# Post-norm attention and expert layer: x on a second queue, expert loads after the last shift load, the first keys by batch, the expert layer written out

**Trace summary.** The page is one execution under the profiler, slowest core; times in us unless marked ns, Lnnn a source line. Parts: engine busy times, 40 slices in busy tenths (PEclk is TensorE's granted clock), DMA queues, the critical chain, the costliest instruction groups (busy, mean ns, idle before and its releaser), DMA issues. The chain is left out here.

```text
span 641.2 us, 9875 instructions
## 1 busy us (share of the span) xinstructions
PE 444.6 (69%) x3479; PEld 338.3 (53%) x3479; DVE 344.8 (54%) x904; ACT 271.4 (42%) x516; POOL 297.5 (46%) x342
## 2 busy tenths in 40 slices
PE   5445999939999999999997202789975493675000
PEld 2134676727776767777764101459964483575000
DVE  6244576825867768687872787934432242232015
ACT  2202666625666666666665810634331130222006
POOL 4492151720727244253000001578787887877730
PEclk9998999968999999999999555559996886879555
DMA  4558053580442616154000090023442442423353
GB/s 114 117 137 273 25 108 104 101 230 2 100 135 64 169 38 177 56 113 119 5 2 2 2 266 20 17 53 81 78 73 49 74 71 48 58 43 33 29 142 140
DMA packets 47547, 55.61 MB, mean 87 GB/s; under 512 B 14635, under 2 KB 37134, under 8 KB 46478
## 3 DMA queue, kind: packets, MB, share of 16 engines
q0 software_dynamic: 28544, 38.10, 28.4%
q1 hardware_dynamic: 18762, 16.84, 8.5%
q10 hardware_dynamic: 196, 0.08, 0.1%
HBM read 30.41 MB, written 24.25 MB: 85 GB/s over the span
## 5 line engine op out<-in xcount | busy, mean ns | idle before, releaser
L601 ACT ACTIVATE probs<-banks 128x512 f32<-128x512 f32 x256 | 147.3, 604 | 129.1 <-PE banks L752 125.7
L963 DVE TENSOR_REDUCE row_max<-banks 128x2 f32<-128x512 f32 x256 | 167.4, 686 | 41.5 <-PE banks L738 39.3
L738 PE MATMUL banks<-k_stack,q_stack 128*128 128x256 f32 x512 | 121.5, 324 | 14.6 <-DMA q_stack<-q_split 14.6
L752 PE MATMUL banks<-q_stack,k_stack 128*128 128x256 f32 x512 | 110.1, 297 | 22.0 <-DMA q_stack<-shift_t 20.2
L517 POOL DMA_INDIRECT summed<-v_ones,to_index x64 | 100.7, 1574 | 24.0 <-issue 20.9
L752 PEld LDWEIGHTS banks<-q_stack,k_stack 128*128 128x128 f32 x512 | 80.2, 194 | 31.5 <-DMA q_stack<-shift_t 22.4
L738 PEld LDWEIGHTS banks<-k_stack,q_stack 128*128 128x128 f32 x512 | 83.0, 203 | 24.2 <-issue 19.1
L425 POOL DMA_DIRECT2D q_stack<-q_split x64 | 35.0, 553 | 122.0 <-PE banks L752 97.4
L639 ACT ACTIVATE hT<-banks,b_cols 128x512 f32<-128x512 f32 x64 | 42.8, 688 | 107.9 <-PE banks L897 106.7
L503 POOL DMA_INDIRECT taken<-x_table,from_index x64 | 64.1, 1001 | 24.5 <-issue 23.9
L766 PE MATMUL banks<-probs,v_ones 128*32 128x256 f32 x1024 | 69.9, 391 | 0.5 <-ACT probs L601 0.5
(11 more groups left out here) (202 smaller groups left out, 668.5 us busy)
## 6 DMA issues: line engine op xcount, KB each, us to landing
k_stack<-k_split POOLq DMA_DIRECT2D x8, 1024.0 KB, 8.7
q_stack<-q_split POOLq DMA_DIRECT2D x64, 128.0 KB, 3.1
k_split<-k_hi POOLq DMA_DIRECT2D x16, 256.0 KB, 5.8
q_split<-q_hi POOLq DMA_DIRECT2D x16, 256.0 KB, 7.6
w_buf<-in_L_ffn_W SPq DMA_DIRECT2D x16, 256.0 KB, 3.2
x_table<-rows SPq DMA_DIRECT2D x1, 2176.0 KB, 14.6
k_split<-k_lo POOLq DMA_DIRECT2D x8, 256.0 KB, 10.2
q_split<-q_lo POOLq DMA_DIRECT2D x8, 256.0 KB, 10.4
```

Of the source, the lines that this page charges most:

```text
L601: s.activation(probs[:, NR * (m % 2) + r], ps_second[:, head % 2], ACT.Exp, scale=SCALE).then_inc(exp_done, 1)
L738: mm = t_.matmul(ps_first[:, u % 3, i * SEQ:(i + 1) * SEQ], q_stack[:, b % SLOTS, r, gg, i * P:(i + 1) * P], k_stack[:, ring, gg, side], s ...
L752: mm = t_.matmul(ps_second[:, u % 2, j * SEQ:(j + 1) * SEQ], k_stack[:, ring, gg, side, j * P:(j + 1) * P], q_stack[:, b % SLOTS, r, gg], ...
L963: v.tensor_reduce(row_max[:, m % NG, 2 * r:2 * r + 2], ps_first[:, u % 3].rearrange("p (i j) -> p i j", i=2), AX, ALU.max).then_inc(first_ ...
```

**Old kernel.**

- median of 3 runs: 644.04 us
- the profiled execution's own time: 642.92 us
- its span, first to last instruction: 641.2 us
- PE busy: 444.6 us (69%)
- DVE busy: 344.8 us (54%)
- POOL busy: 297.5 us (46%)
- ACT busy: 271.4 us (42%)
- mean granted clock of TensorE: 0.85 of full

**Task.**

```python
# attention, 16 heads of 8, keys and values from a latent of 32
q = x @ Wq + bq;  latent = x @ Wl + bl;  k = latent @ Wk + bk;  v = latent @ Wv + bv
attn = softmax(einsum('bihd,bjhd->bhij', q, k) * 8 ** -0.5)
x = layernorm(x + einsum('bhij,bjhd->bihd', attn, v).reshape(B, S, D) @ Wo + bo)
# experts choose tokens: 8 experts, each the 1024 tokens with its highest gate
S = sigmoid(xt @ Wg).T;  G, I = top_k(S, 1024)
hid = gelu(einsum('ekh,ehf->ekf', xt[I], W1) + b1)        # 128 -> 512, exact gelu
out = (einsum('ekf,efh->ekh', hid, W2) + b2) * G[..., None]
x = layernorm(x + zeros.at[I].add(out))
```

**Change tried.** What it does:

- x: the first four tiles as before; tiles 4 to 7 behind the constant blocks of ring 0; each of the six other pairs (256 KB) in a load of its own from ScalarE's queue, at steps 4, 36, 68, ... (`LOAD_X_AT`), one semaphore per pair.
- Expert loads: behind the last of the 64 shift loads.
- Constant blocks: one set of three writes per ring. Ring 0's stand where all stood; ring 1's follow the late loads. POOL waits for ring 0 only before its first key load, and for ring 1 before the key load of pair 1.
- First keys: for pair 0, one load per batch (512 KB in pieces of 1 KB), batch 0's keys and queries first, then batch 1's.
- Expert layer: no loops, registers, `passed` or copies of indices. The first layer is one product of unrounded float32 tiles per 128 hidden units; the rounding and cutting of weights and of gathered rows is gone. Each expert's scatter has a semaphore of its own. POOL gathers once table and indices are there, and waits for `sum_out` only before the first scatter.

```diff
@@ SP
+            def write_blocks(ring):
+                block_of = lambda split, first, last: split[ring, :, 0, first:last].rearrange("r d g s i -> r (d g s i)")
+                sp.dma_start(block_of(q_split, 0, DH), probs[0:NR * 2 * DH, 0:2]).then_inc(blocks_out[ring], 16)
+                sp.dma_start(block_of(k_split, 1, DH), probs[0:NR * 2 * (DH - 1), 0:2]).then_inc(blocks_out[ring], 16)
+                sp.dma_start(block_of(k_split, 0, 1), probs[0:NR * 2, 2:4]).then_inc(blocks_out[ring], 16)
             sp.wait_ge(zeros_set, 2)
-            sp.dma_start(block_of(q_split, 0, DH), probs[:, 0:2]).then_inc(blocks_out, 16)
-            sp.dma_start(block_of(k_split, 1, DH), probs[0:2 * NR * 2 * (DH - 1), 0:2]).then_inc(blocks_out, 16)
-            sp.dma_start(block_of(k_split, 0, 1), probs[0:2 * NR * 2, 2:4]).then_inc(blocks_out, 16)
+            write_blocks(0)
...
+            write_blocks(1)
             for m in range(BATCHES * NG):
                 load_shift(m)
-                if m == 0:
-                    sp.dma_start(rows[:, 8:, 0:D], x_tiled[:, 8:]).then_inc(x_in[2], 16)
-                elif m == EXPERTS_AT:
-                    for dst, src in expert_loads:
...
+            for dst, src in expert_loads:
+                sp.dma_start(dst, src).then_inc(experts_in, 16)
+            for side in range(2):
+                load_w1(side, side)
+                load_w2(side, side)
@@ POOL
-            pool.wait_ge(blocks_out, 16 * N_BLOCKS)
             split(0)
-            load_k(0)
+            pool.wait_ge(blocks_out[0], 16 * N_BLOCKS)
             for b in range(2):
+                pool.wait_ge(k_stored, 16 * TERMS)
+                g.dma_start(k_stack[:, 0, :, b].bitcast(F32),
+                            k_split[0, :, :, :, :, b].rearrange("r t d g i -> (r t d) g i")).then_inc(k_half_in[b], 16)
                 pool.wait_ge(padding_set, b + 1)
                 load_q(b)
...
             pool.wait_ge(found, 1)
             pool.wait_ge(table_out, 16)
+            gather(0)
+            gather(1)
+            pool.wait_ge(found, 2)
+            gather(2)
             pool.wait_ge(sum_out, 16)
...
+            for e in range(4, EXPERTS):
+                gather(e)
+                scatter(e - 2)
+            scatter(EXPERTS - 2)
+            scatter(EXPERTS - 1)
@@ ACT
             for step in range(STEPS):
+                p, k = divmod(step - LOAD_X_AT, PREP_STEPS)
+                if k == 0 and 2 <= p + 2 < PAIRS:
+                    act.dma_start(rows[:, 4 * p + 8:4 * p + 12, 0:D], x_tiled[:, 4 * p + 8:4 * p + 12]).then_inc(x_in[p + 2], 16)
...
-            act.wait_ge(second_full, ALL_HEADS)
-            round_w1(0, 0)
@@ PE
+                    if b < 2:
+                        pe.wait_ge(k_half_in[b], 16)
...
-                    t_.matmul(ps_up[:, f], w1_hi[:, side, cols], taken_hi[b][:], start=True, stop=False)
-                    t_.matmul(ps_up[:, f], w1_hi[:, side, cols], taken_lo[b][:], start=False, stop=False)
-                    t_.matmul(ps_up[:, f], w1_lo[:, side, cols], taken_hi[b][:],
-                              start=False, stop=True).then_inc(up_full, 1)
+                    t_.matmul(ps_up[:, f], w1_buf[:, e % 2, f * P:(f + 1) * P], taken_t[blk % 2], start=True,
+                              stop=True).then_inc(up_full, 1)
@@ DVE
-            cut_w1(0, 0)
...
-                v.tensor_copy(hi[:], ps_turn).then_inc(taken_hi_made, 1)
-                dve.wait_ge(taken_hi_made, 4 * n + blk + 1)
-                v.tensor_tensor(lo_[:], ps_turn, hi[:].bitcast(F32), ALU.subtract).then_inc(turned_copied, 1)
+                v.tensor_copy(taken_t[blk % 2], ps_turn).then_inc(turned_copied, 1)
```

302 lines of the change are left out of this document (106 added, 196 removed).

**Outcome.** Run time went down by 2.7%.

The changed kernel takes 625.05 us, the median of four runs (624.74 to 625.27), against 642.44 us for the kernel before beside it (four runs, 639.19 to 645.37): a ratio of 0.973, 95% interval 0.968 to 0.978. It was forecast at 622 us. The profiled execution took 624.74 us with a span of 623.0 us, 18.2 us less than the span before.

What follows compares the result with a forecast made beforehand. TensorE, waiting for shift loads behind bulk loads, was taken to pace attention, POOL's indirect DMAs the expert layer. Gains 8.2 + 11.8 + 1.9 + 0.6 + 0.2 less 1.0 and 0.7 gave 21.0 us: 642.92 to 622 us, range 615.5 to 631 us.

Steps and rivals of the forecast that it cites:

- x out of SP's queue: Attention: shift waits of 0.90 and 5.81 us and a slow restart go, 8.2 us gained; issues cost 1.0, new waits 0.7.
- TensorE works at half speed after a stop: Attention: 4.8 us of work after each stop is slow; two starts becoming one gives back 1.5 us.
- Expert loads: Attention: loads behind the last shift load remove the 10.90 us wait and its slow restart, 11.8 us gained.
- no wait above 1.5 us: Attention, sign of the forecast: TensorE waits for no shift load longer than 1.5 us.
- First product: Start of attention: split blocks and keys per batch bring it forward 1.9 us, between 1.5 lost and 3 gained.
- the third rival: Start: ring 1's blocks and early x slow the first stores by up to 4 us; 624 to 626 us, chance 15%.
- The rule named in the prediction: Constant blocks: engines follow a transfer's dimensions; with four rows for eight, each ring takes as long as both did together.
- DVE's cut 0.6 us, index 0.2 us: Between attention and first gather: dropping DVE's weight cut gains 0.6 us, dropping the index copy 0.2 us.
- Expert layer, nothing: Expert layer: POOL sets the pace, loops and `passed` get no price, TensorE's 10 us extra stays hidden; zero.
- the first rival: Expert layer: TensorE at half speed bounds it, 31 us over six experts, giving 653 us; chance 4%.
- The second (x loads stall): Attention: six x loads still hold up shift loads, 637 us if each costs 2.7 us, likely about 630; chance 8%.
- The fourth: Attention: long waits only change cause, to the second pair's keys or queries; half of 20 us stays, 632 us; chance 5%.

Runs made afterwards that it cites:

- x_act: Kernel before with only x of pairs 2 to 7 loaded pair by pair from ScalarE's queue; 632.38 us, ratio 0.982.
- exp_late: Kernel before with only the expert loads moved behind the last shift load; 632.35 us, ratio 0.981.
- whole_keys: Changed kernel with pair 0's keys loaded in one transfer of 1 MB; 624.49 us, ratio 0.972.
- x2_early: Changed kernel with x of pair 2 loaded on SP's queue behind the late loads instead of from ScalarE's; 625.32 us, ratio 0.975.
- one_set: Changed kernel with both rings' constant blocks in one set again, eight rows per write, not four; 623.16 us, ratio 0.967.
- double_up: Changed kernel with each product of the experts' up layer issued twice; 631.07 us, ratio 0.979.
- x_sp: Kernel before with x of pairs 2 to 7 in the same six loads on SP's queue, each behind a shift load; 649.64 us, ratio 1.006.
- both: one_set with pair 2's x early on SP's queue, other x loads twenty steps later, and every pair's keys loaded per batch; 619.30 us, ratio 0.9615.

**Why the prediction was right, and where not.**

- **x out of SP's queue, 8.2 us less 1.0 for the issues and 0.7 for new waits.** The stretch gave 4.3 us. The mechanism stands in part (x_act keeps 2.1 of the 6.7 us of these waits), the size failed in one step. The new waits were taken as 0.7 us and are 1.06 + 2.96 = 4.0 us. I had judged them by the three small waits elsewhere, but in pair 1 shift load 2 takes 11.4 us to land beside the pair's own stores, where in later pairs none takes more than 9.5 us. The issues cost less: 0.37 to 0.40 us each. That a second slow start would go is right, there is none in pair 1. But "TensorE works at half speed after a stop" was more than the rows gave: behind the stop of 2.96 us the clock is at full.
- **Expert loads, 11.8 us.** 12.6 us in the trace, about 12 us in exp_late. Right. The transposes of b1 do not wait. But pair 4 is 2.4 us longer than before, with a wait of 1.51 us for shift load 24 and the clock at 0.63 from 162 to 166 us; "all pairs within a microsecond of 36 us" and "no wait above 1.5 us" are wrong there. The same wait stands in four of the variants with x loads at the same step, 1.5 to 2.3 us at 162 to 163 us (whole_keys, x2_early, one_set and double_up), and why the clock fell behind it no run says.
- **First product, 1.9 us.** It is the step that failed: +0.2 us, at the bound of the third rival (624 to 626 us), into which the median falls. The price of ring 1's blocks, bounded at 0 to 4 us, I had taken with that of the x load as 0.7 us together; one_set shows 2.8 us or more. The rule named in the prediction would have given the direction, and I gave it 15%. The gains came: POOL's cut is 0.95 us earlier, and both together are 2.55 us in one_set against their forecast sum of 2.6 us.
- **DVE's cut 0.6 us, index 0.2 us.** The cut is gone, DVE starts at 339.52 us right behind the logits at 339.43 us. The stretch to the gather gained 0.75 us more than both, which I had not priced: the first gather starts 0.3 us behind DVE's index where it was 1.2 us before, and of these 0.9 us I had counted the copy's 0.2 us alone.
- **Expert layer, nothing.** It gained 1.6 us, within the 2 us that were allowed. Part of it are the waits for a landed scatter, 0.63 us shorter where before shows 2.60 us: taking `passed` and the registers away is worth that only where POOL really waits, not in the 0.30 us gaps. TensorE's new price is real and hidden. At full clock one block's first layer ran from 549.48 us to the second layer at 552.33 us, 2.85 us, and runs from 532.14 to 535.58 us now, 3.44 us, which is 0.15 us more per 128 hidden units and 9.4 us over 64 of them:

```profile
549.48 0.48 PE L895 MATMUL banks<-k_hi,k_stack 128*128 128x512 f32 x1
```

```profile
528.14 2.84 PE L873 MATMUL banks<-w_buf,hT 128*128 128x128 f32 x24
...
532.14 1.88 PE L858 MATMUL banks<-k_hi,w_buf 128*128 128x512 f32 x4
...
535.58 2.84 PE L873 MATMUL banks<-w_buf,hT 128*128 128x128 f32 x24
```

  One block takes 535.58 - 528.14 = 7.4 us, as the first rival had worked out, against 6.8 us before. The rows of lengths that the prediction added up overlap in time, so its 0.16 us came out right although lengths are not the measure; the distance from start to start is.
- **Rivals.** The first (TensorE at half clock, slower) did not come: the clock was 0.81. double_up shows the room: 64 more products, 66 us by their line, cost 5 us, so the 10 us of work that the prediction priced fit. The second (x loads stall) is not seen with the loads on ScalarE's queue; with them on SP's, x_sp waits 27.0 us, of which 11.78 us stand behind the expert loads. The fourth did not come in its own terms, keys or queries of the second pair: TensorE still waits for shift loads, 4.0 us in pair 1.

By terms the sum was 21.0 us and the trace gives 18.2 us: 2.1 us from the first product, 3.3 us from the waits in pair 1, 2.4 us from pair 4 are missing, and the stretch to the first gather, the expert layer, the last pairs and the cheap issues gave 5 us back. That the time came within 3 us of the forecast is therefore in part luck: misses of 7.8 us one way and 5 us the other.

**What to carry to other kernels.**

When a transfer is split so that the first part is ready sooner, look at what its shape does to the whole: four rows for eight kept fewer DMA engines busy, and 0.95 us won at the cut cost 2.8 us or more at the first product. Small loads that pace the matrix engine want a queue with nothing else in it, but that does not make them quick: beside the stores of another queue they took up to 11.4 us to land, 1.7 us elsewhere. What covers that is the lead with which they are issued. Before blaming a neighbour, count off which transfer the wait is for; the one issued last before it was not the one. And when parts measured one by one sum to more than the whole, look in the traces for a wait that two of them shortened, and at how much that wait differs between executions.

**What the runs showed of the hardware.**

- The same six loads of 256 KB took 0.37 to 0.40 us to issue on ScalarE's queue and 0.44 to 3.28 us on SP's, where the shift loads are; the kernel was 17 us longer with them there, 8.1 us of it a wait behind other loads.
- Writes of four rows for eight: DMA share 0.22 for 0.47 from 5 to 7 us, 0.41 for 0.61 from 8 to 14 us, and 0.52 for 0.24 afterwards.
- A 4 KB shift load on a queue with nothing else in it landed 1.74 us after its issue at 68.21 us, and 11.4 us after its issue at 50.51 us, beside POOL's stores.
- At full clock an unrounded product of 512 columns took 0.86 us from start to start (3.44 us for four), three rounded ones 0.71 us (2.85 us for four times three).
- With 64 products (66 us by their line) added to a stretch of 208 us, the granted clock was 0.93 where it had been 0.81, and the stretch grew by 5 us.
- What follows a stop of TensorE is not told by its length: in pair 1 one of 2.96 us in the changed kernel was followed by full speed, and one of 2.33 us in both by half of it. The windows behind these stops, columns as above, first of the changed kernel, then of both:

```profile
62.00:64.00 2.00, 2.00 (x18) 1.82 (x22) 0.79 (x2) 1.47 (x4) 0.00 (x0) 1.00 0.49 195
```

```profile
58.00:60.00 2.00, 2.00 (x11) 2.00 (x10) 0.59 (x1) 1.35 (x3) 1.56 (x3) 0.50 0.21 72
```
